# The second recurrence's gates: three products in the same PSUM columns instead of two shares summed by VectorE

## The diff under test

TensorE's products of one gate all add into the same 8 columns of PSUM: high weights with the high part of h, low weights with the high part, high weights with the low part, each a product of 8 columns. A step had 12 products of 8 columns (low weights) and 12 of 16 (high weights); it has 36 of 8. The two sums on VectorE, their tiles and their semaphores are gone, ScalarE reads the gates in PSUM, and VectorE waits for the tanh of gate o before it forms h. No low-weight product of gate o is done ahead of the wait for the low part of h any more.

```diff
@@ -138,7 +138,6 @@
-        gf_sum, o_sum = sb("gf_sum", [P, 2 * K, B]), sb("o_sum", [P, K, B])
@@ -185,7 +184,6 @@
-        gf_ready, o_ready = sem("gf_ready"), sem("o_ready")
@@ -333,7 +331,7 @@
-        GF, O = ([bank[n][:, 0:CH * gates * K * 2 * B].rearrange("p (t g h b) -> p t g h b", t=CH, h=2, b=B) for n in banks]
+        GF, O = ([bank[n][:, 0:CH * gates * K * B].rearrange("p (t g b) -> p t g b", t=CH, b=B) for n in banks]
                  for gates, banks in ((2, (2, 3)), (1, (4, 7))))
@@ -457,36 +455,30 @@
-                project(banks[c % 2][:, :, at, 0, :], Wkh, Wkl, g, m, x_parts[:, c % 2], start=at == 0)
+                project(banks[c % 2][:, :, at, :], Wkh, Wkl, g, m, x_parts[:, c % 2], start=at == 0)
 
             def step2(t, s):
 
                 c, u = divmod(s, CH)
                 step_gf, step_o = GF[c % 2][:, u], O[c % 2][:, u]
 
-                def low_weights(psum, gate, blocks):
-                    for m in blocks:
-                        for k in range(K):
-                            nc.tensor.matmul(psum[:, (gate % 2) * K + m, 0, :], Wrl[:, gate, k, m * P:(m + 1) * P],
-                                             hh_[:, k * B:(k + 1) * B], start=False, stop=False, skip_group_check=True)
-
-                def high_weights(psum, gate):
+                def products(psum, gate, weights, part):
                     for m in range(K):
                         for k in range(K):
-                            last = nc.tensor.matmul(psum[:, (gate % 2) * K + m], Wrh[:, gate, k, m * P:(m + 1) * P],
-                                                    h_parts[:, :, k * B:(k + 1) * B], start=False, stop=False,
-                                                    skip_group_check=True)
+                            for w in weights:
+                                last = nc.tensor.matmul(psum[:, (gate % 2) * K + m, :], w[:, gate, k, m * P:(m + 1) * P],
+                                                        part[:, k * B:(k + 1) * B], start=False, stop=False,
+                                                        skip_group_check=True)
                     return last
 
                 pe.wait_ge(s_hi_ready, t + 1)
-                low_weights(step_gf, 0, range(K))
-                low_weights(step_gf, 1, range(K))
-                low_weights(step_o, 2, range(1))
+                products(step_gf, 0, (Wrh, Wrl), hh_)
+                products(step_gf, 1, (Wrh, Wrl), hh_)
                 pe.wait_ge(s_lo_ready, t + 1)
-                high_weights(step_gf, 0)
-                high_weights(step_gf, 1).then_inc(gf_psum, 1)
-                low_weights(step_o, 2, range(1, K))
-                high_weights(step_o, 2).then_inc(o_psum, 1)
+                products(step_gf, 0, (Wrh,), hl_)
+                products(step_gf, 1, (Wrh,), hl_).then_inc(gf_psum, 1)
+                products(step_o, 2, (Wrh, Wrl), hh_)
...
@@ -638,13 +630,14 @@
-            def step2(t):
-                act.wait_ge(gf_ready, t + 1)
-                gates = gf_sum[:, :, :].rearrange("p (g m) b -> p g (m b)", g=2)
+            def step2(t, s):
+                c, u = divmod(s, CH)
+                act.wait_ge(gf_psum, t + 1)
+                gates = GF[c % 2][:, u].rearrange("p (g m) b -> p g (m b)", g=2)
                 nc.scalar.activation(cell_gates, gates, ACT.Tanh, scale=UNSCALE / 4)
                 nc.scalar.activation(cell_add[:, :, 3], gates[:, 0], ACT.Tanh, scale=UNSCALE / 4).then_inc(gf_tanh, 1)
-                act.wait_ge(o_ready, t + 1)
-                nc.scalar.activation(gz[:, :], flat(o_sum[:, :, :]), ACT.Tanh, scale=UNSCALE / 4).then_inc(o_tanh, 1)
+                act.wait_ge(o_psum, t + 1)
+                nc.scalar.activation(gz[:, :], O[c % 2][:, u].rearrange("p m b -> p (m b)"), ACT.Tanh, scale=UNSCALE / 4).then_inc(o_tanh, 1)
                 act.wait_ge(c_ready, t + 1)
                 nc.scalar.activation(tcell[:, :], cells[:, :, 4], ACT.Tanh).then_inc(c_tanh, 1)
 
...
@@ -932,18 +925,7 @@
             def step2(t, s, between, t0, parity):
 
 
-                c, u = divmod(s, CH)
-
-                def shares(gates, psum):
-                    return nc.vector.tensor_reduce(gates[:, :, :], psum[c % 2][:, u].rearrange("p g h b -> p g b h"),
-                                                   AX_X, ALU.add)
-
-                dve.wait_ge(gf_psum, t + 1)
-                shares(gf_sum, GF).then_inc(gf_ready, 1)
                 between()
-                dve.wait_ge(o_psum, t + 1)
-                shares(o_sum, O).then_inc(o_ready, 1)
-
                 dve.wait_ge(gf_tanh, t + 1)
                 nc.vector.tensor_tensor_scan(flat3(cells[:, :, :]), flat3(cell_mul), flat3(cell_add), 0.0,
                                              ALU.mult, ALU.add).then_inc(c_ready, 1)
@@ -957,6 +939,7 @@
                 if s == TS - 1:
                     x3_high(t0, CH, TS - 1, parity)
 
+                dve.wait_ge(o_tanh, t + 1)
                 dve.wait_ge(c_tanh, t + 1)
                 nc.vector.scalar_tensor_tensor(hh_, gz[:, :], 1.0, tcell[:, :], ALU.add, ALU.mult)\
                     .then_inc(s_hi_ready, 1)
```

More of the change, by code:

```diff
@@ L465, in step2 @@
                 step_gf, step_o = GF[c % 2][:, u], O[c % 2][:, u]
-                def low_weights(psum, gate, blocks):
-                    for m in blocks:
-                        for k in range(K):
-                            nc.tensor.matmul(psum[:, (gate % 2) * K + m, 0, :], Wrl[:, gate, k, m * P:(m + 1) * P],
-                                             hh_[:, k * B:(k + 1) * B], start=False, stop=False, skip_group_check=True)
-                def high_weights(psum, gate):
+                def products(psum, gate, weights, part):
                     for m in range(K):
                         for k in range(K):
-                            last = nc.tensor.matmul(psum[:, (gate % 2) * K + m], Wrh[:, gate, k, m * P:(m + 1) * P],
-                                                    h_parts[:, :, k * B:(k + 1) * B], start=False, stop=False,
-                                                    skip_group_check=True)
+                            for w in weights:
+                                last = nc.tensor.matmul(psum[:, (gate % 2) * K + m, :], w[:, gate, k, m * P:(m + 1) * P],
+                                                        part[:, k * B:(k + 1) * B], start=False, stop=False,
+                                                        skip_group_check=True)
                     return last
                 pe.wait_ge(s_hi_ready, t + 1)
-                low_weights(step_gf, 0, range(K))
-                low_weights(step_gf, 1, range(K))
-                low_weights(step_o, 2, range(1))
+                products(step_gf, 0, (Wrh, Wrl), hh_)
+                products(step_gf, 1, (Wrh, Wrl), hh_)
                 pe.wait_ge(s_lo_ready, t + 1)
-                high_weights(step_gf, 0)
-                high_weights(step_gf, 1).then_inc(gf_psum, 1)
-                low_weights(step_o, 2, range(1, K))
-                high_weights(step_o, 2).then_inc(o_psum, 1)
+                products(step_gf, 0, (Wrh,), hl_)
+                products(step_gf, 1, (Wrh,), hl_).then_inc(gf_psum, 1)
+                products(step_o, 2, (Wrh, Wrl), hh_)
+                products(step_o, 2, (Wrh,), hl_).then_inc(o_psum, 1)
                 if 1 <= u <= 3 * K:
@@ L662, in _ @@
             for s in range(TS):
-                step2(s)
+                step2(s, s)
             def tile(t0, nets, _):
                 for s in range(TS):
-                    step2(t0 + s)
+                    step2(t0 + s, s)
                     step3(t0 + s, s, nets)
```

## The program it belongs to

```python
x = x + _L0_cond_ref(cond_1024, x, ...)        # first recurrence
x = x + _L1_cond_ref(x, cond_1024, ...)
x = x + _L2_cond_ref(x, Wk, Wr, cond_1024, cond_1024)
x = x + _L3_cond_ref(x, cond_1024, ...)        # expert networks

def _L2_cond_ref(x, Wk, Wr, c0, h0):
    x_proj = jnp.einsum('bli,ig->blg', x, Wk)
    def step(carry, xp_t):
        c, h = carry
        gates = xp_t + h @ Wr                  # [8, 768]
        f, o, g = jnp.split(gates, 3, axis=-1)
        sf = jax.nn.sigmoid(f)
        c_new = c * sf + (1.0 - sf) * jnp.tanh(g)
        h_new = jax.nn.sigmoid(o) * jnp.tanh(c_new)
        return (c_new, h_new), h_new
```

## The kernel as it stood

| | before |
|---|---|
| time, median of 3 runs | 1379.06 us (1378.63 to 1379.58) |
| profiled execution, span | 1381.3 us |
| PE busy | 1125.3 us (81%), 24262 products |
| DVE busy | 1102.6 us (80%) |
| ACT busy | 570.8 us (41%) |
| chain that ended last, by engine | PE 65%, DVE 23%, ACT 6%, issue 5% |
| from 715 to 1350 us (recurrence with expert networks): PE, DVE, ACT busy | 585.17, 536.28, 344.35 of 635 us |

### Its profile

One profiled execution on the slowest core, in us unless ns is written; L12 is line 12 of the kernel. 1 busy time (PEld: TensorE's weight loads), 2 busy tenths in 40 slices (PEclk: granted clock), 3 DMA queues, 4 the chain that ended last, 5 costly groups with the idle time before them and its releaser, 6 DMA issues.

```text
span 1381.3 us, 59803 instructions
## 1 busy us (share of the span) xinstructions
PE 1125.3 (81%) x24262; PEld 1014.7 (73%) x24262; DVE 1102.6 (80%) x5376; ACT 570.8 (41%) x2624; POOL 171.1 (12%) x216
## 2 busy tenths in 40 slices
PE   4235888888888888886159998999989999989975
PEld 3224777777777777775148887888878888979974
DVE  5888777777777777777888887888888888878878
ACT  1012333333333333333125554555555555545541
POOL 3995000000000000001000000000000000000016
PEclk9999999999999999999999999999999999999997
DMA  6332000000000000000000000000000000000002
GB/s 214 112 120 84 2 0 0 0 0 0 0 0 0 0 0 0 0 0 3 0 2 3 3 3 4 3 3 3 4 4 3 3 3 3 3 4 3 3 2 61
DMA packets 9084, 22.62 MB, mean 16 GB/s; under 512 B 1864, under 2 KB 4048, under 8 KB 8912
## 3 DMA queue, kind: packets, MB, share of 16 engines
q1 hardware_dynamic: 8912, 20.22, 4.8%
HBM read 18.12 MB, written 2.10 MB: 15 GB/s over the span
## 4 chain that ended last, share of the span: by engine, by line
PE 65%; DVE 23%; ACT 6%; issue 5%; DMA 1%; DVEq 0%; SPq 0%
PE bank L348 21%; PE bank L506 13%; PE bank L515 12%; PE bank L327 8%; PE bank L476 5%; PE bank L470 5%; DVE hs L736 4%; ACT pre L607 3%; DVE rh_hi L817 2%; DVE h_parts L831 2%; DVE stage L991 1%; DVE rh_lo L820 1%; DVE pre L736 1%; DVE X L1106 1%; DVE cells L948 1%
## 5 line engine op out<-in xcount | busy, mean ns | idle before, releaser
L515 PE MATMUL bank<-E2h,stage 128*128 128x256 f16 x1136 | 233.7, 277 | 26.2 <-DVE stage L991 26.0
L506 PE MATMUL bank<-stage,E1h 128*128 128x128 f16 x2272 | 239.9, 224 | 3.2 <-DVE stage L927 2.9
L348 PE MATMUL bank<-hs,U0h 128*128 128x8 f16 x2048 | 173.6, 170 | 70.3 <-DVE hs L736 67.8
L348 PEld LDWEIGHTS bank<-hs,U0h 128*128 128x128 f16 x2048 | 135.7, 104 | 110.7 <-DVE hs L736 106.6
L506 PE MATMUL bank<-stage,E1l 128*128 128x128 f16 x1136 | 211.4, 224 | 0.0
L506 PEld LDWEIGHTS bank<-stage,E1h 128*128 128x128 f16 x2272 | 188.1, 101 | 5.0 <-DVE stage L927 3.5
L657 ACT ACTIVATE stage<-bank,eb1s 128x128 f32<-128x128 f32 x568 | 170.1, 359 | 38.5 <-PE bank L506 34.7
L327 PE MATMUL bank<-x_parts,W0h 128*128 128x64 f16 x1560 | 161.3, 216 | 28.1 <-DVE x_parts L907 28.1
L470 PE MATMUL bank<-h_parts,Wrl 128*128 128x8 f16 x3072 | 152.2, 167 | 37.0 <-DVE h_parts L961 28.6
L644 ACT ACTIVATE cell_buf<-gf_sum 128x32 f32<-128x32 f32 x256 | 66.8, 261 | 257.3 <-DVE gf_sum L938 257.3
L470 PEld LDWEIGHTS bank<-h_parts,Wrl 128*128 128x128 f16 x3072 | 122.5, 97 | 63.5 <-DVE h_parts L961 43.7
(11 more groups left out here) (157 smaller groups left out, 2995.5 us busy)
## 6 DMA issues: line engine op xcount, KB each, us to landing
stage<-in_ew SPq DMA_DIRECT2D x20, 512.0 KB, 3.6
X<-in_xT SPq DMA_DIRECT2D x4, 512.0 KB, 9.3
out<-rows_last SPq DMA_DIRECT2D x16, 128.0 KB, 2.4
pre<-in_w SPq DMA_DIRECT2D x1, 768.0 KB, 4.3
stage<-in_c SPq DMA_DIRECT2D x1, 768.0 KB, 7.1
pre<-in_u SPq DMA_DIRECT2D x1, 768.0 KB, 8.6
eb2b<-in_eb SPq DMA_DIRECT2D x1, 640.0 KB
stage<-in_w SPq DMA_DIRECT2D x1, 512.0 KB, 3.8
```

The source lines that it names most:

```text
L348: last = nc.tensor.matmul(psum[:, m, :], w[:, gate, k, m * P:(m + 1) * P], a[:, k * B:(k + 1) * B], start=False, stop=False, skip_group_ch ...
L506: last = nc.tensor.matmul(out_, w[:, m, cols], x[:, h, k, :], start=k == 0 and n == 0, stop=k == K - 1 and n == 2)
L515: last = nc.tensor.matmul(acc, part[:, s % 2, j, :], w[:, m, f * D:(f + 1) * D], start=f == 0 and n == 0, stop=False, skip_group_check=True)
```

## Timing with the edit

Run time went up by 3.1%.

The changed kernel takes 1420.64 us (1420.48 to 1427.02, 4 executions) against 1379.32 us of the kernel before on the same chip: ratio 1.0308, 95% interval 1.0288 to 1.0328. It is slower by 41.3 us. The profiled execution's span is 1418.8 us, 1.8 us under its own timed 1420.59 us. The profiled execution of the kernel before spans 1381.3 us, so it ran some 4 us longer than the median of that kernel.

A forecast was written before the change was run, and what follows sets the result against it. The prediction took TensorE to bound the steady steps: 15 tiles x 14 steps x 0.30 = 63 us more, less 8, so 1379 + 55 = 1434 us, put at 1432 for slack in some steps, range 1415 to 1445.

The forecast's parts named there:

- 12 products cost 0.31 us a step: Second recurrence: TensorE pays 26 ns for each of 12 added products, 0.31 us a step, if issue sets their price.
- TensorE sets the pace there: Steady part of the second recurrence: TensorE bounds the 2.19 us step, the recurrence almost as long; removing the sum adds slack.
- 0.30 us net: Added TensorE time a step, 0.31 less the wait for h's low part; 15 tiles x 14 steps gives 63 us.
- (30 x 0.30 - 8): 0.30 us added in each of 30 border steps, less 8 us gained there and in the first 16 steps.
- summed growth of 55 us: Whole kernel: 63 us more from added products, less 8 us from the sums' removal, on top of 1379 us.
- The strongest way to the other side: All 256 steps: the recurrence is the limit, TensorE fills in; 0.1 us shorter each, near 1353 us; chance of faster 0.06.
- 2 us in the first 16 steps: First 16 steps: removing VectorE's sum gains 0.15 us a step, 16 x 0.15 = 2 us.
- 6 us at the tile borders: Some two steps at each of 15 tile borders: removing the sum gains 0.2 us each, 30 x 0.2 = 6 us.

The follow-up runs named there:

- kernel without low weights: The kernel before without its 12 low-weight products, which are left out of the gates; VectorE's sum stays: 1377.41 us, ratio 0.9972.
- 24 narrow products: The changed kernel without its 12 products with the low part of h, leaving 24 of 8 columns, sums gone: 1364.27 us, ratio 0.9875.

## Afterwards

### Why the prediction was right in its direction and a little high

The steps of the second recurrence come in tiles of 16. From the second tile on each step also carries blocks of the expert networks, 32 blocks in nine of the tiles (two in most steps) and 40 in six (mostly three). The inner steps are steps 3 to 14 of a tile, the border its steps 15, 0, 1 and 2. Step times are from the profiled executions.

**The main cause of the outcome.** The change gives TensorE 12 more products a step, and TensorE cannot take them in its slack. With those 36 products alone put into the kernel before, VectorE's sums kept, it took 1439.1 us against 1380.7, and its inner steps became as long as those of the changed kernel (262.4 us in the 32-block and 202.7 us in the 40-block tiles, against 262.4 and 203.4). With the 24 products of before and the sums gone, it took 1359.5 us. So the products cost some 60 us, the sums' removal gives back some 20, and the kernel ends 41 us slower: 1420.6 us against 1379.3.

**What a product costs.** It was forecast that a product's columns (8 or 16) set no price and that 12 products cost 0.31 us a step. That held nearly (12 x 24.6 ns is 0.30 us): 36 products take 0.885 us, 24.6 ns each; in the kernel with 24 products and no sums, 12 of 16 columns took 0.30 us and 12 of 8 columns 0.28 us. The Trainium skill, "TensorE: Matmul & The Clock Gate", section "Back-to-back issue gap", puts the gap of products up to 64 columns at about 25 ns, the issue floor; the trace agrees, at 24.6 ns with a new weight load for each. The same section gives some 81 ns a product for pairs of weight load and product at 128 columns in sustained work; here twelve such pairs take 0.67 us, 56 ns each, and the measurement decides.

**The step that failed: "TensorE sets the pace there".** This was read from the unbroken chain through TensorE in the steady step, with 0.30 us net as the price of the added products in 14 steps of each tile, 63 us. In the 40-block tiles it was right: 0.31 us a step. In the 32-block tiles it was not: 0.18 us a step, as TensorE had slack there. Taking 12 products out of the kernel before left the two-block step at 2.26 us, not shorter than 2.19, so the recurrence set it; and with the sums gone the same 24 products needed only 2.10 us. The change thus moved the limit in these steps from a recurrence of 2.19 us to TensorE at 2.40 us: the first 0.09 us of added work cost nothing.

The forecast had seen where this slack stood and given it too little. It took 0.31 us down to 0.30 us net because the new order no longer waits for the low part of h. But the 24 products took 0.67 us with waits in the group and 0.58 us without (the kernel with the sums gone), so the step grew by 0.885 - 0.67 = 0.21 us. For the 108 inner steps of the 32-block tiles 0.30 us a step is 32.4 us, where 19.7 us were measured: 12.7 us too much. The borders and the first tile, forecast at 1 us more together (30 x 0.30 - 8), came out at 2.5 us less, which adds 3.5 us; the 40-block tiles cost 0.5 us more than forecast. That makes nearly all of the 15.8 us between the summed growth of 55 us and the 39.2 us by which the steps grew. For slack in some steps the forecast took off only 2 us, 1434 to 1432.

**The strongest way to the other side** named in the forecast said that the recurrence is the true limit and the kernel would end near 1353 us. Its first half was true of two-block steps, and the kernel with the sums gone and 24 products shows what it is worth, 1359.5 us. But a limit that is 0.09 us above the next one does not protect from 0.30 us of added work on that next one.

**What the sums' removal brings.** Forecast were 2 us in the first 16 steps and 6 us at the tile borders. The first tile gained 2.9 us (34.6 to 31.7). The borders gained nothing on balance (175.9 to 176.2 us): step 0 of the tiles gained 5.5 us, but step 2 lost 3.7 us and step 15 lost 2.4 us. The border sums also hold stretches at half the TensorE clock, which fall on different borders in different kernels. At the five borders where the kernels all kept the full clock, a border took 10.6 us before, 11.1 us with the 36 products and the sums kept, 9.8 us with 24 products and the sums gone, and 10.4 us with the whole change. So the sums weigh 0.7 to 0.8 us at a border, and the added products take 0.5 to 0.6 us of it back.

### What to carry to other kernels

A chain of waits that runs through one engine without a break doesn't say that this engine has no slack: where two loops are nearly equal, the chain shows the one that ended last and hides the other. Look for short waits inside a group of instructions (ten products in 0.30 us here, 0.23 us when nothing holds them), and price an instruction by a run of it without a wait. For small products TensorE's price here was their number, not their columns (24.6 ns with 8 columns, 25 ns with 16). So putting the two parts of h side by side in one product, at the price of a sum on another engine, pays while TensorE is at or near its limit. In the first tile, without network work, TensorE was not, and there the sum cost more than the products (34.6 us with the sums and 24 products, 31.7 us without them and with 36).

### What the runs showed of the hardware that was not expected

- TensorE starts later when it has been idle. In the kernel before, in the midst of products, the first wide weight load starts 0.05 us after the low part of h (1003.04 against 1002.99). In the kernel without low weights, TensorE idle for 0.55 us, the low part is written at 1001.65, the weight load starts at 1001.76 and the first product at 1001.80. This fits a step of 2.26 us there and in most of the first 16 steps of the kernel before (2.25 to 2.26 us), where TensorE is idle too, against 2.19 us with the queue full; that it is the only cause was not tested.

```profile
1001.48 0.17 DVE L963 TENSOR_TENSOR h_parts<-h,h_parts 128x16 f16<-128x16 f32 x1
...
1001.76 0.38 PEld L476 LDWEIGHTS bank<-h_parts,Wrh 128*128 128x128 f16 x12 [0.55 <-DVE h_parts L957]
1001.80 0.44 PE L476 MATMUL bank<-h_parts,Wrh 128*128 128x16 f16 x12 [0.30 <-DVE h_parts L963]
```

- TensorE stands still for 2.3 to 3.0 us, with no releaser in the trace, at the same three tile borders in every kernel: the fourth, the ninth and the fourteenth tile after the first (at the fourteenth twice, save in the kernel without low weights). In the changed kernel one such stop is 2.54 us, with h written 2.77 us before its end (1048.19 to 1050.96). The timeline, first the instruction that writes h:

```profile
1048.03 0.16 DVE L944 SCALAR_TENSOR_TENSOR h_parts<-gz,tcell 128x16 f16<-128x16 f32 x1
...
1050.96 0.18 PE L469 MATMUL bank<-h_parts,Wrh 128*128 128x8 f16 x1 [2.54 <-issue]
```

  In the program these are the places where a loop over two tiles starts its second pass, so loading code anew is a candidate; it was not isolated. The stops don't explain the difference between the kernels: they come to 10.7 us in the kernel before and 10.4 us in the changed one, though the code fetched grew from 2.00 to 2.38 MB.

- TensorE's granted clock falls to half (0.50, that is 1.2 instead of 2.4 GHz) for 3.4, 6.8 or 10.2 us at some borders. The kernel before by windows: length, busy us and instructions of PE, PEld, DVE, ACT and POOL, then the granted clock, the DMA share and GB/s:

```profile
762.00:763.00 1.00, 1.00 (x12) 0.87 (x9) 0.65 (x5) 0.53 (x4) 0.00 (x0) 0.50 0.00 0
...
769.00:770.00 1.00, 1.00 (x19) 0.93 (x16) 0.78 (x6) 0.80 (x3) 0.00 (x0) 1.00 0.00 0
```

  It falls at all three borders with a stop. Of the twelve others it falls at 2 in the kernel before, 3 in the changed one, 6 with the products alone, 2 with the sums gone alone and 5 with 24 narrow products. In the kernel before such a border took 11.9 us against 10.3 us in tiles of the same kind at the full clock. At the border around 762 us TensorE had stood still for 1.06 us up to 759.73; it did so for as long up to 994.47, at a border that kept the clock. What decides it stays open. The inner steps are hardly touched, so the main reading doesn't hang on it.
